# A gate tile and the first transposes moved within TensorE's order in a hybrid RWKV, Mamba and feed-forward block

### Which function is being tuned?

```python
x = x + rwkv(layernorm(x))
x = x + ffn(layernorm(x))          # h = silu(gate(x)) * up(x); down(h)
x = x + mamba(layernorm(x))
x = x + ffn(layernorm(x))

# mamba
x, gate = split(hidden @ in_proj_w.T)          # 1024 columns each
u = silu(causal_conv4(x) + conv_b)
dt_lr, Bm, Cm = split(u @ x_proj_w.T)          # 128, 16 and 16 columns
delta = softplus(dt_lr @ dt_proj_w.T + dt_proj_b)
h = h * exp(delta * A) + (delta * u) * Bm      # along the sequence, 16 states
y = (sum_n h * Cm + u * D_param) * silu(gate)
out = y @ out_proj_w.T
```

### Which lines change?

The seventh gate tile goes from behind the delta matmuls to between the third and the fourth pair of U. In steps 1 to 13 the wait for the second Silu of the gates and the transposes of the early feed-forward go from before the second half of the projection into its middle, after four of its eight products. In the last two steps the wait goes from before the second half of the projection to behind it.

```diff
-EARLY_GATES = 2
+EARLY_GATES, MIDDLE_GATES = 2, 1
...
-                def project(i, t, side):
+                def project(i, t, side, halfway=None):
...
                     for k in range(ME):
+                        if halfway and k == ME // 2:
+                            halfway()
                         last = T_.matmul(o[:, t, :], sgm[i % 2][:, k, t * P:(t + 1) * P], wo[:, k, :], start=(k == 0), stop=(k == ME - 1))
...
                     for q in range(ME // 2):
+                        if q == ME // 2 - 1:
+                            gate(1, 4 + EARLY_GATES, 4 + EARLY_GATES + MIDDLE_GATES)
                         pe.wait_ge(m_u, 4 * i + q + 1)
...
-                    gate(1, 4 + EARLY_GATES, 8)
+                    gate(1, 4 + EARLY_GATES + MIDDLE_GATES, 8)
                     pe.wait_ge(m_sg, 2 * i + 1)
                     if back:
                         project(i - 1, 0, b)
                     mamba = norm_no("M", i + 1) if more else None
                     F, L = ffn_no(*late(i)), norm_no(*late(i))
-                    pe.wait_ge(m_sg, 2 * i + 2)
+
+                    def first_turn():
+                        pe.wait_ge(m_sg, 2 * i + 2)
+                        turn(norm_no(*early(i)) if f1 else L, side_early(i))
+
+                    if f1 and back:
+                        project(i - 1, 1, b, first_turn)
+                    else:
+                        if back:
+                            project(i - 1, 1, b)
+                        first_turn()
                     if f1:
                         E_, L_ = ffn_no(*early(i)), norm_no(*early(i))
-                        turn(L_, side_early(i))
-                        if back:
-                            project(i - 1, 1, b)
                         ffn(E_, L_, side_early(i), (m_res, i), L)
                         ffn(F, L, side_late(i, f1), (f_res, E_ + 1), mamba)
                     else:
-                        project(i - 1, 1, b)
-                        turn(L, side_late(i, f1))
                         ffn(F, L, side_late(i, f1), (m_res, i), mamba)
```

### What does the profiler show before the change?

One profiled execution on the slowest core, in us unless ns is written; L12 is line 12 of the kernel. 1 busy time (PEld: TensorE's weight loads), 2 busy tenths in 40 slices (PEclk: granted clock), 3 DMA queues, 4 the chain that ended last, 5 costly groups with the idle time before them and its releaser, 6 DMA issues.

```text
span 3484.6 us, 46858 instructions
## 1 busy us (share of the span) xinstructions
PE 3204.3 (92%) x12704; PEld 2325.5 (67%) x12704; DVE 3133.7 (90%) x5676; ACT 2609.9 (75%) x5276; POOL 2485.7 (71%) x1964
## 2 busy tenths in 40 slices
PE   6898989899999999999999999999999999976738
PEld 5666766676777767676767676767677777754525
DVE  7998984699999999999999999999999999999990
ACT  6777773687888887878887887878787878776740
POOL 1444444396969696969696969697979697968680
PEclk9999999999999999999999999999999999988869
DMA  3222223111111111111121112121211120111110
GB/s 115 67 85 83 72 67 116 58 37 38 43 38 43 41 40 41 41 40 46 37 47 34 47 34 52 28 55 26 57 25 55 25 55 25 55 26 36 28 34 6
DMA packets 119381, 165.39 MB, mean 47 GB/s; under 512 B 8544, under 2 KB 84192, under 8 KB 118624
## 3 DMA queue, kind: packets, MB, share of 16 engines
q1 hardware_dynamic: 119136, 162.63, 16.8%
HBM read 128.39 MB, written 25.69 MB: 44 GB/s over the span
## 4 chain that ended last, share of the span: by engine, by line
POOL 48%; issue 21%; DVE 16%; PE 7%; ACT 4%; DMA 3%; DVEq 1%; POOLq 0%; SPq 0%; ACTq 0%
POOL dBu L938 26%; POOL yacc L951 17%; DVE D L1454 5%; DVE U L1403 4%; PE W L1195 3%; DMA BC<-bc_scratch 2%; DVE prod L1475 1%; PE W L1229 1%; POOL NV L314 1%; DVE D L1478 1%; POOL EO L302 1%; DMA bc_scratch<-bcS 1%; POOL MX L287 1%; DVE qX L668 1%; POOL MX L285 1%
## 5 line engine op out<-in xcount | busy, mean ns | idle before, releaser
L938 POOL TENSOR_TENSOR dBu<-U,BC 128x512 f32<-128x512 f32 x1024 | 1308.6, 1291 | 334.0 <-DMA BC<-bc_scratch 330.4
L1454 DVE TENSOR_TENSOR_SCAN D<-D,hc,dBu 128x256 f32<-128x256 f32 x2048 | 1446.5, 750 | 19.5 <-ACT D L1110 19.4
L1195 PE MATMUL W<-nT,wffn 128*128 128x256 f32 x5632 | 1229.4, 381 | 6.9 <-ACT nT L979 6.9
L1195 PEld LDWEIGHTS W<-nT,wffn 128*128 128x128 f32 x5632 | 1061.6, 189 | 181.1 <-issue 13.4
L1110 ACT ACTIVATE D<-delta,A 128x256 f32<-128x256 f32 x2048 | 891.5, 468 | 350.8 <-DVE yacc L1488 329.7
L951 POOL TENSOR_TENSOR yacc<-yacc,prod 128x512 f32<-128x512 f32 x752 | 957.5, 1273 | 165.7 <-DVE prod L1475 161.2
L1229 PE MATMUL W<-wffn,hT 128*128 128x512 f32 (+1 forms) x1408 | 617.5, 594 | 8.3 <-DVE hT L1372 8.3
L1475 DVE TENSOR_TENSOR prod<-D,BC 128x512 f32<-128x512 f32 x752 | 513.8, 683 | 0.1
L1229 PEld LDWEIGHTS W<-wffn,hT 128*128 128x128 f32 (+1 forms) x1408 | 262.8, 190 | 327.1 <-issue 307.8
L1195 PE MATMUL W<-nT,win 128*128 128x256 f32 x2048 | 452.4, 382 | 30.2 <-ACT xext L1027 22.9
L1195 PEld LDWEIGHTS W<-nT,win 128*128 128x128 f32 x2048 | 391.9, 192 | 92.1 <-ACT xext L1027 23.7
(11 more groups left out here) (133 smaller groups left out, 2981.1 us busy)
## 6 DMA issues: line engine op xcount, KB each, us to landing
BC<-bc_scratch SPq DMA_DIRECT2D x256, 256.0 KB, 4.7
XM<-x_scratch SPq DMA_DIRECT2D x29, 512.0 KB, 6.1
X<-x_scratch SPq DMA_DIRECT2D x17, 512.0 KB, 3.6
ix<-idx SPq DMA_DIRECT2D x33, 255.0 KB, 2.9
X<-x SPq DMA_DIRECT2D x16, 512.0 KB, 3.4
XR<-x SPq DMA_DIRECT2D x16, 512.0 KB, 3.4
x_scratch<-XR SPq DMA_DIRECT2D x16, 512.0 KB, 3.6
out<-X SPq DMA_DIRECT2D x16, 512.0 KB, 2.7
```

Source lines behind the costliest of these rows:

```text
L938: nc.gpsimd.tensor_tensor(dBu[e % 4][:], U[:, 2 * j:2 * j + 2, :], BC[slot][:, 0:1, :].to_broadcast([P, 2, CH]), ALU.mult).then_inc(s_dBu, 1)
L1195: last = T_.matmul(dst, lhsT, rhs, start=(n == 0), stop=(n == len(terms) - 1))
L1454: V.tensor_tensor_scan(D[:, m, :], D[:, m, :], dBu[e % 4][:, m % 2, :], hc[:, n, m:m + 1], ALU.mult, ALU.add).then_inc(s_scan, 1)
```

### What were the times without the change?

| | |
|---|---|
| time, median of 3 runs | 3488.43 us (3487.74 to 3488.74) |
| profiled execution: its own time, its span | 3486.4 us, 3484.6 us |
| busy share of the span: PE, DVE, ACT, POOL | 92%, 90%, 75%, 71% |
| one step, 2011.1 to 2182.3 us: length | 171.2 us |
| busy in it: PE, DVE, ACT, POOL | 167.85, 163.74, 139.94, 141.45 us |
| granted TensorE clock in it | 1.00 |
| VectorE waits in a like stretch, 2010 to 2181 us | 3.6 us for ScalarE's Silu, 1.7 us for delta's matmuls, 1.4 us for exponentials |

### What was expected?

A middle step of the second stage was taken as limited almost equally by two streams, TensorE's and VectorE's. Thirteen steps gaining 0.8 us each (10.4 us), less about 1 us at the first step, gave 3479 us, between 3466 and 3490.

### Did it help?

Change in run time: -0.26%.

The changed kernel takes 3479.00 us (median of 9 runs, 3475.14 to 3479.89); the kernel before took 3487.74 us beside it (9 runs, 3485.80 to 3488.74). The ratio is 0.9974, with a 95% interval of 0.9964 to 0.9984: about 8.7 us or a quarter of a per cent faster, and outside what the measurement leaves open.

The account below looks back on a forecast made before the run.

Parts of the forecast that it names:

- The head of the step: Second stage, on VectorE's path up to delta, the exponentials and the gates' Silu: 1.1 us longer from the moved gate tile.
- start the feed-forward: TensorE in a middle step: feed-forward starts when nT is ready, at 2054.0 instead of 2055.7.
- VectorE's wait for ScalarE's Silu: Before a feed-forward product: shrinks from 2.21 to about 0.3 us, pays for the longer head and leaves 0.8 us.
- Step 0: First step of the second stage, where only the gate tile moves: loses about 1 us.
- The way to the other side: Rival: ScalarE's queue holds VectorE's product; 1.1 us paid in sixteen steps, 3506 us; slower by over 0.2% had chance 0.20.

### Why was the prediction right in its time and only partly in its reasons?

The forecast was 3479 us and the kernel took 3479.0 us, where the kernel before took 3487.7 us beside it. The main cause of the gain is that the first transposes stand in the middle of the projection's second half: with them alone moved, the kernel takes 3464.0 us against 3485.5 us, a gain of 21.5 us. In the profiled execution that comes in two ways in the thirteen steps with two feed-forwards: each is 1.24 us shorter (16.1 us), and the falls of TensorE's clock to half, 1.7 us each in five of the steps before, are gone (8.5 us); step 0, the last two steps and the first stage gave about 2 us back. The gate tile takes a good part of it back: with it alone moved the kernel takes 3509.3 us, and the full change ends at a ratio of 0.9974 where the transposes alone end at 0.9938, a difference of about 12.5 us.

- The head of the step was said to become 1.1 us longer, since a gate tile of 1.81 us goes into a gap of 0.69 us. VectorE's wait for the matmuls of delta, which the exponentials need, grew from 1.04 to 1.95 us in one step of the trace and to 1.79 us in the typical one, so the head became 0.75 to 0.91 us longer. The mechanism was right, the size somewhat high. It is a loss in full: without the gate tile each of the thirteen steps is 0.78 us shorter, 10.1 us together.
- TensorE was to start the feed-forward about 1.7 us earlier, limited by its transposed input nT. Counted from the head of the step it started 1.74 us earlier, after a wait of 0.66 us for nT. This was right.
- VectorE's wait for ScalarE's Silu was to shrink from 2.21 to about 0.3 us, which would pay for the head and leave 0.8 us in each step. This term was mis-sized: the wait stayed at 1.05 us. The prediction took what the feed-forward's first Silu gains for what VectorE gains, but VectorE waits there for the second Silu. The first came 1.0 us earlier, even more than forecast; then ScalarE, no longer held by TensorE, was held 0.62 us by VectorE itself, and the second came only 0.3 us earlier. With the transposes alone moved, where the head keeps its length, the same 0.62 and 1.05 us stand. A typical step became 0.46 us shorter, not 0.8, so this way brings 13 x 0.46 = 6.0 us of the 10.4 us that were forecast.
- What made up for it was not in the forecast at all. Of the thirteen steps five were 1.7 us longer before, since the granted clock fell to half behind TensorE's stand (its idle time) of about 2.1 us before the transposes and the rest of the projection ran slowly. The prediction took one step of 171.2 us as typical of all, and the closing of that stand only as an earlier start. With the old order kept and the stand filled by matmuls of no use, the falls vanish and the kernel is 7.6 us faster, although TensorE has more to do. In the profiled execution of the full change two falls are left, and the thirteen steps are 11.1 us shorter instead of 6.0.
- Step 0 was to lose about 1 us. It lost 2.95 us in the profiled execution; with the gate tile alone moved it lost 1.65 us. But it also took 0.65 and 0.8 us more in the two runs that leave step 0 as it was, so not all of this is the change. With the full change TensorE's clock stood at half for 17.1 us in step 0, and for 13.7 us with the gate tile alone; why, the runs don't show.
- The way to the other side said that ScalarE's own queue holds VectorE's product back and that the longer head is paid in all sixteen steps, 3506 us. ScalarE does hold part of the gain back, but it waits for VectorE before it does, and the rest of the gain came. The last two steps did not pay: they took 422.2 us, 422.8 us before. A time like the one named (3509.3 us) came only when the gate tile was moved without the transposes, where the clock fell in twelve of the thirteen steps.

The parts fit: the transposes alone shorten a typical step by 1.24 us, the gate tile alone lengthens one without a fall of the clock by 0.71 us, and together that is 0.53 us, where 0.46 us was measured. That the forecast met the time is luck in part: it put the gain by the order 4.4 us too high in the thirteen steps and did not see about 5 us that came by the clock.

### What carries over to other kernels?

Where an engine waits twice in a step, look at what hangs on each wait before filling it: here a gate tile put ahead of a product that the other engines wait for (delta) made a step about 0.75 us longer, while projection work that had to be done anyway, put ahead of the late wait, cost nothing and let the feed-forward start earlier. When a wait shrinks less than forecast, look at which of several like instructions it was for: here the first Silu came 1.0 us earlier and the second, which the wait was for, 0.3 us. List the lengths of all repetitions of a step before taking one as typical; two lengths for the same work, with more busy time of TensorE in the longer one, are a reason to look at the granted clock. A stand of TensorE that costs a step nothing by its length (171.26 us with it, 171.18 us with it filled) can still cost 1.7 us by the clock behind it, and even useless matmuls in it can shorten the kernel.

### What did the runs show of the hardware?

Behind a stand of TensorE the granted clock was at half (1.2 of 2.4 GHz) for some microseconds in part of the steps, in a stage where TensorE is busy 98% of the time. In the thirteen steps of each kernel, one profiled execution each, such falls came 12 times with stands of 3.79 us (the gate tile alone), 5 times with stands of 2.08 to 2.10 us (before), twice with stands of 1.9 to 2.2 us (the full change), and not at all in the two kernels whose longest stands there were 1.7 us (the transposes alone) and under 1.0 us (the useless matmuls). A fall behind a stand of 2.09 us cost the step 1.7 us. Why the same stand brings a fall in one step and none in the next, the traces don't show, and no limit is read from these counts.
